# Silu as one ScalarE function in two mixtures of experts, with the order of the second one's tail changed

### What is the reference?

```python
# first mixture: 16 routed experts and a shared one, with biases
up = jax.nn.silu(jnp.einsum('td,edh->teh', xt, Wu) + bu)
gt = jnp.einsum('td,edh->teh', xt, Wg) + bg
act = up * gt * w_full[:, :, None]
y = jnp.einsum('teh,ehd->td', act, Wd) + w_full @ bd
sh = jax.nn.silu(xt @ sWu + sbu) * (xt @ sWg + sbg)
y = y + sh @ sWd + sbd
...
# second mixture: 8 routed experts and a shared one, no biases
h1 = jnp.einsum('td,eid->tei', x2, w1)
h3 = jnp.einsum('td,eid->tei', x2, w3)
h = jax.nn.silu(h1) * h3
y = jnp.einsum('tei,edi,te->td', h, w2, cw)
z = jax.nn.silu(x2 @ sw1.T) * (x2 @ sw3.T) @ sw2.T
```

### What was edited?

In the first mixture the three ScalarE operations that add the gate's bias become silu with that bias; in the second ScalarE takes silu straight from PSUM. The tanh of the first mixture, and the VectorE operation that made `gated` in both, are gone; VectorE multiplies once. Small activations of two elements behind the gating's exp and behind the last unit name the function (silu, then exp) that is to come. In the second mixture ScalarE copies the shared expert's product into the odd sum, so VectorE no longer adds it, the parity of the two sums is swapped, and VectorE takes the last unit's activations ahead of the first unit's sums. The other mixtures only have their semaphore counts adapted.

```diff
-            before = sum(m["n"] - 1 + m["bias"] + (m["per_unit"] > 1) for m in MOE[:L])
-            return before + e + 1 + (MOE[L]["bias"] and e > b2_after(L))
+            before = sum(m["n"] - 1 + m["bias"] + (m["per_unit"] > 1) - copied_first(i) for i, m in enumerate(MOE[:L]))
+            return before + e + 1 - copied_first(L) + (MOE[L]["bias"] and e > b2_after(L))
+
+        def copied_first(L):
+
+            return L == 1
...
-                    if b == 0 and e >= len(Y_BANKS):
+                    if b == 0 and e == len(Y_BANKS) and copied_first(L):
+                        pe.wait_ge(shared_copied, 1)
+                    elif b == 0 and e >= len(Y_BANKS):
...
-                    for half, (to, ready) in enumerate(((gate, gate_biased), (lin, lin_biased))):
+                    for half, (to, ready) in enumerate(((gate, th_ready if L == 0 else gate_biased), (lin, lin_biased))):
...
-                                        ACT.Identity, bias=bias_of[:, c:c + 1])
+                                        ACT.Silu if L == 0 and half == 0 else ACT.Identity, bias=bias_of[:, c:c + 1])
...
-                        sc_.wait_ge(gate_biased, biased_through(L, u))
-                        act_(th[:, f, 0:w], gate[:, f, 0:w], ACT.Tanh, scale=0.5).then_inc(th_ready, 1)
                     elif m["kind"] == "silu":
...
-                            sc_.wait_ge(gated_ready, U - 1)
-                        act_(th[:, f, 0:w], hidden_psum(U, 0), ACT.Tanh, scale=0.5).then_inc(th_ready, 1)
+                            sc_.wait_ge(act_ready, U - 1)
+                        act_(gate[:, f, 0:w], hidden_psum(U, 0), ACT.Silu).then_inc(th_ready, 1)
...
                 gate_exp()
+                if m["kind"] == "silu":
+                    act_(table[0:T, :], filler[0:T, 0:2], ACT.Silu)
...
                     functions(u)
+                    if copied_first(L) and u == m["units"] - 1:
+                        sc_.wait_ge(y_psum, m["e0"] + 1)
+                        act_(h_odd[0:T, :], y_of(L, 0), ACT.Copy).then_inc(shared_copied, 1)
+                    if m["kind"] == "silu" and u == m["units"] - 1:
+                        act_(table[0:T, :], filler[0:T, 0:2], ACT.Exp)
...
-                    other = gate[:, f, 0:w] if m["bias"] else hidden_psum(U, 0)
-                    stt(out=gated[:, f, 0:w], in0=th[:, f, 0:w], scalar=1.0, in1=other,
-                        op0=ALU.add, op1=ALU.mult).then_inc(gated_ready, 1)
+                    if m["kind"] == "swiglu":
+                        stt(out=gated[:, f, 0:w], in0=th[:, f, 0:w], scalar=1.0, in1=gate[:, f, 0:w],
+                            op0=ALU.add, op1=ALU.mult).then_inc(gated_ready, 1)
...
-                        last = stt(out=a, in0=gated[:, f, 0:w], scalar=0.5,
-                                   in1=lin[:, f, 0:w] if m["bias"] else hidden_psum(U, 1), op0=ALU.mult, op1=ALU.mult)
+                        last = tt(a, gate[:, f, 0:w], lin[:, f, 0:w] if m["bias"] else hidden_psum(U, 1), ALU.mult)
...
-                        if apart and e == 1:
+                        apart, copied = two_sums(L), copied_first(L)
+                        if copied and e == 0:
+                            continue
+                        if apart and e == 1 and not copied:
...
-                        to = h_odd if apart and e % 2 else h
+                        to = h_odd if apart and e % 2 != copied else h
...
-                    if u >= LAG and m["kind"] == "silu":
+                    if u >= LAG and L == 0:
                         weighed(u - LAG)
                     if u < m["units"] and m["kind"] != "relu":
                         activations(u)
-                    if u >= LAG and m["kind"] != "silu" and not put_off(L, u):
+                    if u >= LAG and L > 0 and not put_off(L, u):
                         weighed(u - LAG)
```

More of the change, by code:

```diff
@@ L278, in build_tower @@
         y_psum, y_added = sem("y_psum"), sem("y_added")
+        shared_copied = sem("shared_copied")
         mean_ready = sem("mean_ready")
@@ L819, in functions @@
                         sc_.wait_ge(gate_min, u + 1)
-                        sc_.wait_ge(gated_ready, U - 1)
+                        if u >= 2:
+                            sc_.wait_ge(gated_ready, u - 1)
                         act_(th[:, f, 0:w], gate[:, f, 0:w], ACT.Tanh, scale=0.5 * 1.702).then_inc(th_ready, 1)
@@ L1168, in activations @@
                     if m["kind"] == "swiglu":
-                        dve.wait_ge(gate_biased, biased_through(L, u))
+                        dve.wait_ge(gate_biased, u + 1)
                         ts(gate[:, f, 0:w], gate[:, f, 0:w], 7.0, None, ALU.min).then_inc(gate_min, 1)
@@ L1175, in activations @@
                     dve.wait_ge(th_ready, U + 1)
-                    other = gate[:, f, 0:w] if m["bias"] else hidden_psum(U, 0)
-                    stt(out=gated[:, f, 0:w], in0=th[:, f, 0:w], scalar=1.0, in1=other,
-                        op0=ALU.add, op1=ALU.mult).then_inc(gated_ready, 1)
+                    if m["kind"] == "swiglu":
+                        stt(out=gated[:, f, 0:w], in0=th[:, f, 0:w], scalar=1.0, in1=gate[:, f, 0:w],
+                            op0=ALU.add, op1=ALU.mult).then_inc(gated_ready, 1)
                     if U >= ACT_BUFS:
                         dve.wait_ge(y_psum, UNITS_OF[U - ACT_BUFS]["done"])
-                    dve.wait_ge(gated_ready, U + 1)
                     if m["kind"] == "swiglu":
+                        dve.wait_ge(gated_ready, u + 1)
                         dve.wait_ge(lin_clipped, u + 1)
@@ L1197, in weighed @@
                         last = e == m["n"] - 1
-                        apart = two_sums(L)
-                        if apart and e == 1:
+                        apart, copied = two_sums(L), copied_first(L)
+                        if copied and e == 0:
+                            continue
+                        if apart and e == 1 and not copied:
                             ts(h_odd[0:T, :], y_of(L, e), c, None, ALU.mult).then_inc(y_added, 1)
                             continue
-                        if e == 0:
+                        if e == copied:
                             dve.wait_ge(h_saved, n + 1)
+                        elif copied and e == 2:
+                            dve.wait_ge(shared_copied, 1)
                         elif apart and not (m["bias"] and e == b2_after(L) + 1):
```

### What does the profiler show before the change?

One profiled execution on the slowest core, in us unless ns is written; L12 is line 12 of the kernel. 1 busy time (PEld: TensorE's weight loads), 2 busy tenths in 40 slices (PEclk: granted clock), 3 DMA queues, 4 the chain that ended last, 5 costly groups with the idle time before them and its releaser, 6 DMA issues.

```text
span 173.8 us, 3651 instructions; the slowest of 8 cores (171.7 to 173.8 us)
## 1 busy us (share of the span) xinstructions
PE 167.0 (96%) x1352; PEld 148.9 (86%) x1352; DVE 91.3 (53%) x352; ACT 66.9 (38%) x275; POOL 2.7 (2%) x12
## 2 busy tenths in 40 slices
PE   7899999999999999999999999999999999999993
PEld 4569879997669779879999999999788699999992
DVE  2046756669665885876555555557777621110010
ACT  3023228642321013226546565869212225334330
POOL 5000000000000000000000000000000000000000
PEclk9999999999999999999999999999999999999999
DMA  6899999999999999800179999998520000000000
GB/s 149 228 322 318 341 334 324 344 324 318 366 341 332 332 359 323 293 13 4 37 282 251 294 324 335 362 324 307 190 112 0 2 4 0 4 0 2 0 4 12
DMA packets 6138, 35.69 MB, mean 205 GB/s; under 512 B 676, under 2 KB 1128, under 8 KB 5096
## 3 DMA queue, kind: packets, MB, share of 16 engines
q1 hardware_dynamic: 6120, 35.45, 62.2%
HBM read 35.39 MB, written 0.05 MB: 204 GB/s over the span
## 4 chain that ended last, share of the span: by engine, by line
PE 79%; DVE 12%; DMA 3%; issue 2%; ACT 1%; SPq 0%; DVEq 0%
PE ps L645 22%; PE ps L607 21%; PE ps L649 14%; DMA shared<-patches_dram 3%; PE ps L371 3%; PE ps L567 2%; DVE st L916 2%; PE ps L440 2%; PE ps L463 2%; PE ps L483 2%; PE ps L376 1%; DVE h L1209 1%; DVE xhat L910 1%; PE ps L414 1%; PE ps L385 1%
## 5 line engine op out<-in xcount | busy, mean ns | idle before, releaser
L645 PEld LDWEIGHTS ps<-xm,ring 128*128 128x128 f32 x392 | 55.3, 191 | 2.1
L645 PE MATMUL ps<-xm,ring 128*128 128x68 f32 x392 | 55.2, 263 | 0.0
L607 PE MATMUL ps<-ring,actT 128*68 128x192 f32 x244 | 53.2, 327 | 0.4 <-DVE actT L1189 0.3
L607 PEld LDWEIGHTS ps<-ring,actT 128*68 128x68 f32 x244 | 28.1, 141 | 3.2 <-DVE actT L1189 1.1
L376 PE MATMUL ps<-filler 128*128 128x256 bf16 x203 | 28.4, 286 | 1.6 <-POOL filler L865 1.1
L649 PE MATMUL ps<-xlow,ring 128*128 128x136 f32 x196 | 29.0, 286 | 0.0
L376 PEld LDWEIGHTS ps<-filler 128*128 128x128 bf16 x203 | 20.2, 104 | 6.5 <-DVE mv L917 1.9
L649 PEld LDWEIGHTS ps<-xlow,ring 128*128 128x128 f32 x196 | 25.1, 191 | 0.1
L800 ACT ACTIVATE gate<-ps,bias_of 128x68 f32<-128x68 f32 x65 | 15.9, 315 | 18.5 <-PE ps L645 18.1
L1209 DVE SCALAR_TENSOR_TENSOR h<-ps,cw,h 68x192 f32<-68x192 f32 x22 | 9.0, 409 | 25.1 <-PE ps L607 25.1
L828 ACT ACTIVATE actT<-ps,bias_of 128x68 f32<-128x68 f32 x48 | 10.8, 324 | 14.7 <-PE ps L645 14.6
(11 more groups left out here) (201 smaller groups left out, 162.4 us busy)
## 6 DMA issues: line engine op xcount, KB each, us to landing
ring<-W_dram SPq DMA_DIRECT2D x24, 864.0 KB, 24.5
ring<-W_dram SPq DMA_DIRECT2D x8, 1152.0 KB, 9.0
p_l<-p_l_dram SPq DMA_DIRECT2D x1, 955.0 KB, 11.0
p_l<-p_l_dram SPq DMA_DIRECT2D x1, 905.0 KB, 28.3
shared<-patches_dram SPq DMA_DIRECT2D x2, 390.0 KB, 4.6
p_l<-p_l_dram SPq DMA_DIRECT2D x1, 595.0 KB, 7.9
ring<-W_dram SPq DMA_DIRECT2D x1, 576.0 KB, 19.9
p_m<-p_m_dram SPq DMA_DIRECT2D x1, 368.0 KB, 8.9
```

The source lines that it names most:

```text
L607: last = pe.matmul(y_of(L, e), actT[:, U % ACT_BUFS, k * T:(k + 1) * T], wd[k], start=(b == 0), stop=(b == m["down"] - 1))
L645: last = pe.matmul(hid[:, i * T:(i + 1) * T], wu[i], xm[:, :], start=(at == 0), stop=(at == n_up - 1))
```

### How long did it take before?

| what | value |
|---|---|
| time, median of 3 | 174.56 us |
| profiled execution: its time, span of the slowest core | 175.63 us, 173.8 us |
| PE (matmul) busy | 167.0 us (96%), fillers included |
| PEld (weight load) busy | 148.9 us (86%) |
| DVE busy | 91.3 us (53%) |
| ACT busy | 66.9 us (38%) |
| chain that ended last | PE 79%, DVE 12%, DMA 3%, issue 2%, ACT 1% |
| granted TensorE clock | full in every slice |

### Faster or slower?

The edit saved 0.5% of the run time.

The changed kernel takes 173.86 us (median of 18 runs, 173.26 to 174.78) against 174.57 us (18 runs) for the kernel before: a ratio of 0.995, with a 95% interval of 0.9931 to 0.9969, or 0.5 to 1.2 us. In both profiled executions the slowest core is behind every other one by 1.1 us or more already when TensorE turns its first LayerNorm (11.79 us against 9.77 to 10.66 us before, 11.61 against 10.03 to 10.45 us after); what delays it was not looked into. In the table of the experiments, one run in ten of the kernel with tanh put back and one in ten of the kernel without early loads took over 200 us, with a granted clock of 0.81 to 0.90 on four of the cores, and the ratios leave such slow runs out.

A forecast was written before the change was run, and what follows sets the result against it. TensorE's stream of weights was taken to set the time, except in each mixture's tail, where VectorE's last sums hold up the LayerNorm; 174.56 - 0.35 - 0.5 = 173.7 us, range 172.9 to 174.6 us.

The forecast's parts named there:

- The first term: First mixture's tail: without the last `gated`, the last sums and the LayerNorm start 0.38 us sooner; gain 0.35 us.
- The second term: Second mixture's tail: VectorE's sums come sooner, but TensorE's fillers limit what the LayerNorm gains; gain 0.5 us.
- VectorE's own sum: Second mixture: with silu on ScalarE and the first sum copied, VectorE's fourth sum starts near 59.55 us, 0.65 us sooner.
- the 27 fillers: TensorE, behind second mixture's last product: they fill 61.38 to 64.49 us, to the LayerNorm's end, and begin only 0.45 us earlier.
- The table loads at zero: Four changes of ScalarE's function table, each where ScalarE has nothing urgent, put at zero cost.
- The way to a slower end: First mixture: silu and Identity share no table, two changes per unit add 1.67 us to five units, about 183 us; slower by over 1%: 0.06.
- The total: Whole kernel: 174.56 - 0.35 - 0.5 = 173.7 us, between 172.9 and 174.6 us; within 1%: 0.82.

### Why was the prediction right in its outcome, and where its terms were off?

- **The main cause.** The kernel became 0.5% faster because VectorE has less to do ahead of the last sum of two mixtures, where a chain of its operations, one behind the other, holds up the next LayerNorm. From one turn of the normalised tokens on TensorE (its transposing of xhat, once per sublayer) to the next, the first mixture fell from 21.83 to 21.44 us and the second from 13.59 to 12.90 us, and the sublayers around them kept their lengths. When an unread operation was put where `gated` had stood in the first mixture, 0.33 of its 0.39 us were lost again. So the gain there is VectorE's, and not ScalarE's shorter unit.

- **The first term, 0.35 us for the first mixture:** right, 0.39 us measured. It was read as the 0.38 us between the start of the last `gated` and that of the multiplication behind it.

- **The second term, 0.5 us for the second mixture:** mis-sized, 0.69 us measured. VectorE's own sum had given 0.65 us, and the prediction then cut it to 0.5 us, since the 27 fillers were said to begin only some 0.45 us earlier and to run right up to the LayerNorm's end. Counted from the turn ahead, they began 10.42 us behind it in the kernel before (50.96 to 61.38 us) and 9.92 us in the changed one (50.37 to 60.29 us), 0.50 us sooner. But they had slack. The 27 fillers ran back to back in both kernels, 0.11 us apart, and behind the last of them TensorE's weight load waited for the LayerNorm's result (xhat), 0.34 us before and 0.15 us after; timelines of the weight loads, the kernel before and the changed one:

```profile
64.55 0.37 PEld L371 LDWEIGHTS ps<-p_tok,xhat 68*96 68x96 f32 x2 [0.34 <-DVE xhat L910]
...
63.27 0.37 PEld L376 LDWEIGHTS ps<-p_tok,xhat 68*96 68x96 f32 x2 [0.15 <-DVE xhat L923]
```

The step that failed is that the fillers run right up to the LayerNorm's end and so limit the gain: they did not, the stage shortened by the 0.50 us and by another 0.19 us of this wait, and VectorE's own sum of 0.65 us was nearly right. Little of the slack is left: in the changed kernel the turn follows the start of the last filler by 0.14 us.

- **What of the second mixture did it.** With silu alone it took 13.35 us, with order and copy alone 13.60 us. In both a pause of 0.22 us stood among the sums, which the changed kernel doesn't pay. With the pause moved into a wait, by small unread writes at the start of VectorE's program, they took 13.11 and 13.37 us, gains of 0.48 and 0.22 us; their sum, 0.70 us, fits the 0.69 us. Silu is worth about twice the other edits.

- **The table loads at zero:** right, but by their place. The trace has four of 1.28 us, two while ScalarE would be idle and two while VectorE was still busy with the gating. With the four small activations taken out the third sublayer and the second attention grew by 0.37 and 0.31 us and the second mixture by 0.03 us, so that 0.37 of the 1.08 us was left by the stretches; the timed ratio to the kernel before, 0.9998 (0.9962 to 1.0033), can't tell that from none. The Trainium skill, "ScalarE: Activation LUTs", section "What ACT_TABLE_LOAD costs", puts a load at about 1283 ns and adds about 1380 ns for a drain. The trace agrees with the first (1.28 us) and shows no second: in the changed kernel the next activation began at 27.54 us, right behind a load that ended at 27.53 us, so here the measured 1.28 us holds.

- **The way to a slower end, silu and Identity in different tables:** it didn't happen; six units alternate between them with no load in between. The Trainium skill, "ScalarE: Activation LUTs", section "Table sets: the hidden batching unit", says that cheap functions such as identity and copy are in every set, and the trace agrees for silu's set.

- **The total:** 173.7 us forecast and 173.86 us measured, inside the range of 172.9 to 174.6 us. The two stretches give 1.08 us; the timed ratio, 0.5 to 1.2 us, includes that. The terms added up to 0.85 us, so that the total came within 0.2 us is in part luck: the runs scatter by 1 us, and the stretches gained 0.23 us more than forecast.

### What carries over to other kernels?

In a tail where one engine works back to back and the next stage waits for its last result, an operation taken out can be worth its pitch there, even where the same edit gains nothing ahead of the tail. Here `gated` had a pitch of 0.38 us in the first mixture and 0.46 us in the second, and taking it out gained 0.39 and 0.48 us; the copied sum, with a pitch of 0.33 us, gained only 0.22 us together with the new order. How much more the second mixture can gain that way was not tried; behind the fillers there are 0.15 us of waiting left. A change of ScalarE's function can be hidden if a small activation asks for it where nothing waits for ScalarE: here that was worth 0.7 of the 1.08 us. Read such edits by the length of the stage from one fixed event to the next, since it repeated to 0.02 us where the total scattered by 1 us, and don't take a run with one part alone at its face: a pause of 0.2 us may have moved into the chain or out of it.

### What did the runs show of the hardware that was not expected?

VectorE pauses at a fixed place in its stream of instructions, between the 187th and the 188th record of its trace (waits counted) on all eight cores, and not at a fixed time. In the kernel before, the 187th record is a wait for TensorE and the next one starts 0.80 us behind it, which is room for the pause. In the changed kernel the place lies between two sums that were 0.33 us apart anyway, so it costs nothing there. With silu alone it made the sixth sum 0.22 us late, with tanh put back in the second mixture the third sum 0.21 us; 11 or 9 small writes at the start of the program moved it into a longer wait, and the two stretches fell by 0.24 and 0.23 us. An edit that adds or removes a few instructions early on can therefore shift a later, unrelated stage by 0.2 us, as it did to the second mixture of the kernel with the unread operation (12.90 to 13.08 us).

The place is not the only one. In the changed kernel the 316th record, 128 further on, starts 0.43 us behind the one ahead of it, where the same instruction takes 0.25 us in kernels that have it elsewhere in the count; it lies in the third mixture and costs nothing there. With tanh put back, the 444th record, in the LayerNorm behind the seventh sublayer, came 0.42 us behind the one ahead of it instead of 0.15 us, and that sublayer took 11.82 us instead of 11.56 us; with 9 writes at the start it took 11.55 us. In some kernels nothing shows at these two later places, and why is open.

The Trainium skill, "Runtime: NRT & Kernel Launch", section "Instruction fetch mechanics", says that an engine's instructions are fetched in blocks of 256 and that crossing into the next block is mostly hidden. A crossing would fit a pause that goes with the count of instructions; but the places lie 128 records apart, and that the trace has a record of every instruction was not shown, so that the pause is such a crossing was not shown either.

The second surprise is that a table load that the function itself brings along can start ahead of that function's wait: with the small activations taken out, the one for the third sublayer's exp began at 45.62 us, while the maximum that the exp waited for came at 46.27 to 46.50 us, and so it cost 0.37 us instead of 1.28 us. It isn't always so: the loads for silu began only behind ScalarE's wait for TensorE in the same run, at 26.68 and 54.14 us, and cost next to nothing there.
